# Low parts, last inversions and a prefetch moved around the end of attention, and a first projection done tile by tile

**Profiler page.** The page is one execution under the profiler, slowest core; times in us unless marked ns, Lnnn a source line. Parts: engine busy times, 40 slices in busy tenths (PEclk is TensorE's granted clock), DMA queues, the critical chain, the costliest instruction groups (busy, mean ns, idle before and its releaser), DMA issues.

```text
span 1082.5 us, 16667 instructions
## 1 busy us (share of the span) xinstructions
PE 1023.8 (95%) x5576; PEld 668.6 (62%) x5576; DVE 849.2 (78%) x1338; ACT 762.4 (70%) x1227; POOL 788.6 (73%) x454
## 2 busy tenths in 40 slices
PE   5969999999899999999999999999999898899998
PEld 4957655566455545655465655555555455788887
DVE  5768998798798888988998989898899893544343
ACT  2557887687787787888787888888788674453242
POOL 3242597989799988979999999999899776241300
PEclk9889999999999999999999999999999999899999
DMA  9552102110212120212021111121411016510000
GB/s 272 186 201 60 44 21 60 59 57 30 59 49 65 46 69 22 76 39 76 11 59 36 57 39 47 41 69 35 140 52 51 25 41 229 189 51 10 20 21 20
DMA packets 81477, 74.05 MB, mean 68 GB/s; under 512 B 21200, under 2 KB 69840, under 8 KB 81136
## 3 DMA queue, kind: packets, MB, share of 16 engines
q1 hardware_dynamic: 78448, 65.24, 19.7%
q0 software_dynamic: 1824, 5.91, 1.5%
q10 hardware_dynamic: 1120, 1.84, 0.5%
HBM read 40.71 MB, written 15.20 MB: 52 GB/s over the span
## 4 chain that ended last, share of the span: by engine, by line
PE 55%; POOL 16%; issue 7%; DVE 6%; DMA 4%; ACT 3%; SPq 1%; POOLq 0%; DVEq 0%; ACTq 0%
PE ps L1437 22%; PE ps L1474 14%; POOL acc L1668 12%; PE ps L396 6%; PE ps L416 3%; PE ps L339 3%; PE ps L1424 3%; POOL QL L593 2%; PE ps L1464 2%; PE ps L1453 2%; DVE ring L1526 1%; DMA Ls<-l_scratch 1%; DMA wt_lo_first<-ffn_scratch 1%; DVE top L1542 1%; ACT ring L1613 1%
## 5 line engine op out<-in xcount | busy, mean ns | idle before, releaser
L1668 POOL TENSOR_TENSOR acc<-acc,ring 128x1024 f32<-128x1024 f32 x203 | 487.2, 2400 | 33.0 <-ACT ring L1613 10.4
L1613 ACT ACTIVATE ring<-ring 128x1024 f32<-128x1024 f32 x272 | 288.2, 1062 | 94.6 <-DVE ring L1526 93.3
L1526 DVE TENSOR_TENSOR ring<-ring,ps 128x1024 f32<-128x1024 f32 x272 | 325.6, 1209 | 4.3 <-PE ps L1464 1.1
L1608 ACT ACTIVATE ring<-ps 128x512 f32<-128x512 f32 x544 | 295.1, 595 | 29.0 <-DVE top L1542 13.8
L1542 DVE TENSOR_TENSOR top<-ps,top 128x512 f32<-128x512 f32 x420 | 278.2, 687 | 32.7 <-PE ps L1437 21.3
L1474 PE MATMUL ps<-ring,KN 128*64 128x512 f32 x1088 | 266.7, 608 | 3.4 <-ACT Osb L1619 3.4
L1437 PE MATMUL ps<-QH,k_hi 128*128 128x512 f32 x544 | 240.2, 442 | 13.5 <-ACT ring L1608 11.6
L1437 PE MATMUL ps<-QL,k_hi 128*128 128x512 f32 x544 | 214.3, 394 | 0.0
L1437 PE MATMUL ps<-QH,k_lo 128*128 128x512 f32 x544 | 213.1, 392 | 0.0
L1437 PEld LDWEIGHTS ps<-QH,k_hi 128*128 128x128 f32 x544 | 102.6, 189 | 138.0 <-issue 75.2
L1474 PEld LDWEIGHTS ps<-ring,KN 128*64 128x64 f32 x1088 | 64.9, 136 | 114.7 <-issue 90.9
(11 more groups left out here) (197 smaller groups left out, 1294.7 us busy)
## 6 DMA issues: line engine op xcount, KB each, us to landing
XW<-XS SPq DMA_DIRECT2D x128, 64.0 KB, 1.9
Qf<-RS SPq DMA_DIRECT2D x128, 64.0 KB, 2.0
o_scratch<-Osb SPq DMA_DIRECT2D x32, 256.0 KB, 2.2
RB<-r_scratch SPq DMA_DIRECT2D x62, 128.0 KB, 2.9
outputs_first<-o_scratch SPq DMA_DIRECT2D x12, 512.0 KB, 6.8
RT<-in_rope_q_dram SPq DMA_DIRECT2D x15, 256.0 KB, 3.2
QS<-qt_scratch SPq DMA_DIRECT2D x14, 256.0 KB, 3.0
X<-in_L_attn_x_dram SPq DMA_DIRECT2D x4, 512.0 KB, 8.4
```

The lines of the kernel that those rows point to most:

```text
L1526: v.tensor_tensor(piece, piece, ps[:, MB:MB + 2, :], ALU.subtract).then_inc(shifted, 1)
L1608: e.activation(ring[:, PLACE[n], o, :], ps[:, bank_of("score", n, o), :], ACT.Copy).then_inc(copied, 1)
L1613: e.activation(piece, piece, ACT.Exp, scale=SCALE).then_inc(probs_ready, 1)
L1668: e.tensor_tensor(a, before, ring[:, PLACE[m], :, :], ALU.add).then_inc(probs_summed, 1)
```

**Starting point.**

| | before |
|---|---|
| median of 3 runs | 1080.93 us (1079.1 to 1084.91) |
| profiled execution, its own time | 1084.27 us |
| its span in the profile | 1082.5 us |
| mean granted TensorE clock | 0.984 |
| TensorE (PE) busy | 1023.8 us, 95% |
| VectorE (DVE) busy | 849.2 us, 78% |
| ScalarE (ACT) busy | 762.4 us, 70% |
| GpSimd (POOL) busy | 788.6 us, 73% |

**Reference program.**

```python
h = _layernorm(x, axis=-1) * (1 + ca) + sa
x = x + ga * _L0_attn_ref(h, wq_down, q_norm_w, wq_up, wq_rope, wkv_down, kv_norm_w, wkv_up, wk_rope, wo)
h = _layernorm(x, axis=-1) * (1 + cb) + sb
x = x + gb * _L0_ffn_ref(h, wq_gate, s_gate, wq_up, s_up, wq_down, s_down)

# in the attention
q_c  = _rmsnorm(x @ wq_down.T, q_norm_w)
kv_c = _rmsnorm(x @ wkv_down.T, kv_norm_w)
scores = jnp.einsum('bqhd,bkhd->bhqk', q, k) * scale      # q, k: 128 + 64 (rope) wide
probs = jax.nn.softmax(jnp.where(causal, scores, -jnp.inf), axis=-1)
out = jnp.einsum('bhqk,bkhv->bqhv', probs, v).reshape(bs, seq_len, H * VDIM)
return out @ wo.T

# the feed-forward
return _qlinear(_silu(_qlinear(x, wq_gate, s_gate)) * _qlinear(x, wq_up, s_up), wq_down, s_down)
```

**Patch.**

- On VectorE the low parts of the first chunk's outputs (`low_odd`) and of the output weights (`low_wvo`), eight operations, stood one at a time in slots of the loop. They now stand together behind the last shift.
- The last two inversions (jobs 30 and 31) stood at the end of VectorE's loop. They now stand behind the first chunk's norm.
- VectorE's low parts of the gate and up weights (`WTL`) stood ahead of the first residual and norm. They now stand behind the norm and those inversions. On ScalarE, the root of the first norm now stands ahead of the high parts of those weights.
- The first projection went over the pairs of heads with the four tiles inside. It now goes over the tiles with the pairs inside, and the first two tiles are signalled at the half.
- GpSimd's `prefetch_over_queries` (ten loads) stood behind its loop. It now stands in slot 271 of the loop, ahead of the normalisations of that slot.

```diff
@@ scalar
+        root(0)
         e.wait_ge(self.weights_landed, 32)
         for n in range(2):
             e.activation(self.WTH[:, n, :, :], self.WTF[:, n, :, :], ACT.Copy).then_inc(self.w_high, 1)
-        root(0)
         e.wait_ge(self.down_landed, 16)
@@ vector
+        add_and_measure(0)
+        norm_tokens(0)
+        invert_last()
         for n in range(2):
             e.wait_ge(self.w_high, n + 1)
             v.tensor_tensor(self.WTL[:, n, :, :], self.WTF[:, n, :, :], self.WTH[:, n, :, :].bitcast(F32), ALU.subtract).then_inc(self.w_low, 1)
-        add_and_measure(0)
-        norm_tokens(0)
@@ project_first
-        for g in range(PAIRS):
-            if g % G == 0:
-                k = g // G
-                if k % 2:
-                    e.wait_ge(self.out_low_odd, G * (k // 2 + 1))
-                else:
-                    e.wait_ge(self.out_low, self.BY_POOL.index((0, k)) + 1)
-            for b in range(CB):
+        for b in range(CB):
+            for g in range(PAIRS):
+                if b == 0 and g % G == 0:
+                    k = g // G
+                    if k % 2:
+                        e.wait_ge(self.out_low_odd, G * (k // 2 + 1))
+                    else:
+                        e.wait_ge(self.out_low, self.BY_POOL.index((0, k)) + 1)
                 last = self.project_pair(self.ps[:, 2 + b, 0:D], 0, b, g)
-                if g == PAIRS - 1 and b % 2:
-                    last.then_inc(self.projected, 1)
+            if b % 2:
+                last.then_inc(self.projected, 1)
@@ slots
-            LOWS = {OUTPUTS_AT + 4 * g + 4 + 2 * k: (g, k) for g in range(1, NG, 2) for k in range(G)}
-            WVO_LOWS = {WVO_AT + 3 + 3 * k: k for k in range(PAIRS // 2)}
+            LAST_SHIFT = WEIGH[-1] - 1
@@ VectorE's loop
                         for k in summed_in(n - 3):
+                            if k < TAIL:
+                                invert(k)
+                        if n == LAST_SHIFT:
+                            for k in range(PAIRS // 2):
+                                final.low_wvo(e, k)
+                            for g in range(1, NG, 2):
+                                for k in range(G):
+                                    final.low_odd(e, g, k)
+
+                    def invert_last():
+                        for k in range(TAIL, len(JOBS)):
                             invert(k)
-                        if n in LOWS:
-                            final.low_odd(e, *LOWS[n])
-                        if n in WVO_LOWS:
-                            final.low_wvo(e, WVO_LOWS[n])
-                    final.vector(e)
+
+                    final.vector(e, invert_last)
@@ GpSimd's loop
                         for m in weighed_in[n + 1]:
                             sum_probs(m)
+                        if n == STEPS - 1:
+                            prefetch_over_queries()
                         for k in summed_in(n - 6):
                             if k < TAIL:
                                 normalise(k)
                         if n in EVEN_LOWS:
                             final.low_outputs(e, 0, EVEN_LOWS[n])
-                    prefetch_over_queries()
```

More of the change, by code:

```diff
@@ L256, in low_wvo, with vector @@
         e.tensor_tensor(self.WVL[:, part, :], self.WVO[:, part, :], self.WVH[:, part, :].bitcast(F32), ALU.subtract).then_inc(self.wvo_low, 1)
-    def vector(self, e):
+    def vector(self, e, invert_last):
         v = self.nc.vector
```

**After the run.** The kernel now needs 1.4% more time.

The changed kernel takes 1098.89 us (median of 4 runs, 1097.06 to 1099.3) where the kernel before takes 1081.38 us (median of 4). The ratio is 1.0137 with a 95% interval of 1.011 to 1.0164: it is slower by 1.1 to 1.6%, some 12 to 18 us. The quotient of these two medians of four runs is 1.016; against the median of the 25 runs of the kernel before that were made with the experiments, 1083.47 us, it is 1.014.

The account below looks back on a forecast made before the run. It took the last attention jobs to be bound by a VectorE-ScalarE-TensorE loop, VectorE nearly saturated. 1080.9 + 5.5 + 1 + 4.1 + 1.6 = 1093.1, lowered for possible overlap to 1091.5 us; range 1085 to 1097 us.

Parts of the forecast that it names:

- The gain on VectorE: Last attention scores: moving the eight low-part operations out of VectorE's nearly saturated loop should gain 2.5 us.
- The hold-up of the turn: GpSimd slot 271: ten prefetch issues (7.0 us) delay job 28's normalisation, its store, job 29's sums and last shifts, to 902.7.
- the landing: Load that turns job 29's sums: under the prefetch's traffic it arrives about 5 us after the normalisation at 897.2.
- The net up to the first projection: Up to the first projection: 5.5 us later with the gain counted, plus about 1 us of clock, 6.5 us.
- The clock term: TensorE before the first projection: about 1 us lost to a lower clock after its idle time.
- The last stage: First projection's end to gate/up: late inversions delay the down weight, start at +24.6 instead of +20.5, 4.1 us lost.
- The second inversion: Last stage, VectorE: it needs a turn of sums behind the first inversion's store, some 4 us, so +9.3.
- The clock there: Gate and up in the last stage: some 1.6 us lost at the lower clock behind an idle stretch of 10 us.
- The sum: Whole kernel: 1080.9 + 5.5 + 1 + 4.1 + 1.6 = 1093.1 us.
- That discount: Whole kernel: some terms may overlap or be hidden, so 1091.5 us was said instead of 1093.1.
- The other side: SyncE's chains run quicker without competing loads, early norm returns 6 us: about 1076 us; faster by over 0.5%, chance 0.05.

**Why the prediction was right in direction and short in size.**

**The main cause.** The change is slower because ten loads (the prefetch) issued ahead of a 1.3 us normalisation on GpSimd held back the turn of job 29's sums, which is SyncE's load of them in the layout that VectorE inverts, and VectorE stood idle for 15.97 us in front of the last job's shifts. With the prefetch put back alone, the kernel went from 1.0137 to 0.9981 of the time before; with the prefetch left in its early slot and only the normalisation put ahead of it, to 1.0011. The second cause is the last two inversions behind the norm, which sent the down weight's load out 17 us later; with them put back alone it went to 1.0024.

**The gain on VectorE: right, too small.** What moving the eight low-part operations out of VectorE's loop gains was put at 2.5 us. No working was given for it. In the profiles of before and after the last scores came 7.3 us earlier (with the operations in the loop they came at 890.0 and 891.2 us in two profiles, without them between 882.3 and 885.8 us in six), and with only the low parts moved the kernel took 0.9937 of the time, 6.8 us less. In the loop the eight operations took 11.9 us (4.7 and 7.2), some of them over 2 us each beside GpSimd's; behind the last shift they took 6.1 us. The prediction valued VectorE's time at a fraction of what it was worth in a stretch (868 to 884 us) where that engine was busy for 15.4 of 16 us.

**The hold-up of the turn: right; the landing was mis-sized.** The path was as forecast: issues, normalisation, store, turn, inversion, shifts. The issues took 7.0 us as forecast. But the landing "about 5 us later" took 11.7 us. Five us is about what a turn takes under such traffic with no large store right in front of it: in the kernel before, two turns behind the prefetch took 6.2 and 5.4 us, the first of them while 406 GB/s were moved. Here SyncE issued a 256 KB store 0.5 us ahead of the turn, that store took 11.5 us itself, and both landed within a microsecond of each other, as the traffic of the prefetch ran out. The Trainium skill, "DMA: Bandwidth & Descriptors", section "Queues, rings and completion order", says that each DMA engine takes turns between its queues a packet at a time and takes the descriptors of one queue in order. By that rule the turn's descriptors are taken up only behind those of the store, and the two landings agree. The store alone doesn't do it: with the prefetch put back, a turn behind the same kind of store landed in 2.7 us. That the store adds some 5 us under the traffic is read from the rows (11.7 against 6.2 us); no run has this turn under the traffic without the store. The stretch from scores to shifts came out 14.8 us longer (20.8 against 6.0 us) where 7.7 had been forecast.

**The net up to the first projection: 6.5 us forecast, 9.3 us measured.** The too small gain and the too short landing offset each other in part: shifts began at 904.8 us where 902.7 was forecast. The clock term, 1 us, was about 1.7: eight matmuls of 512 columns took 3.64 us at the granted clock of 0.50 and 1.94 us in the kernel before.

**The last stage: right, somewhat too dark.** Gate and up were forecast 24.6 us behind the first projection's end, because the last inversions' stores and spreads hold back the load of the down weight, and came after 23.1 (20.1 before): a loss of 3.0 us instead of 4.1. The second inversion came 2.4 us behind the first, where 4 us had been given. That this load closes the chain was shown by putting the inversions back alone: the load left 17 us earlier and gate and up followed the projection directly. The clock there cost 2.1 us where 1.6 was said.

**The sum.** The terms gave 1093.1 us; the prediction then took 1.6 us off for terms that "may overlap". None did: each stands one behind the other on the same chain. That discount was the wrong step; the landing (11.7 us instead of 5) and the gain (7.3 us instead of 2.5) were the mis-sized terms. From the forecast of 1091.5 us to the measured 1098.9 us, just above the range of 1085 to 1097, it is 7.4 us. The discount is 1.6 of them, the terms come to 14.4 instead of 12.2 us, which is 2.2, and the new median of the kernel before is 0.5. The last 3.1 us are in no term: the medians differ by 17.5 us and the profiled spans by 14.3, and the profiled run of the kernel before, 1084.27 us, lay 2.9 us above its median. That the too small gain and the too short landing had opposite signs was luck; the landing by itself would have put the time some 5 us further above the forecast.

**The other side.** The early norm was to give 6 us back if SyncE's chains ran quickly. With the prefetch and the inversions both put back, and the early norm kept, gate and up came 4.2 us earlier behind the first projection's start than with the low parts moved alone, and the lower clock took 1.8 us of that back. The kernel took 0.9929 of the time, not separable from 0.9937.

**What to carry to other kernels.**

Moving an issue of loads earlier in an engine's program moves everything behind it later. Look at what the next compute instruction of that engine releases, and at what stands behind *that* in the next engine's program; here 1.3 us of work behind 7 us of issues left VectorE idle for 16 us, two engines further on, and exchanging two neighbours took it away. In the same way, before an operation is moved back as not urgent, follow its result through the issuing engine's queue: the inversions were not urgent, but the load of a weight stood behind their stores.

Test the parts of a bundle one at a time, and then in pairs. This one held a gain of 6.8 us and two losses whose size hung on each other: 10 to 17 us for the early prefetch and 6 to 12 us for the late inversions. It also held a gain that neither the prediction nor the change collected: wherever the last inversions stood in the loop, early loads shortened the stretch from the first projection's start to the end of gate and up by 6 to 7 us (41.7 against 48.5 us, and 40.8 against 46.9 us). The kernel that takes all of it, with the normalisation ahead of the early prefetch and the inversions in the loop, was not run.

**What the runs showed of the hardware.**

- A 4 KB transfer took 11.7 us from issue to landing while 376 GB/s were moved and a 256 KB store of the same queue was in front of it. With the loads issued later, behind the same kind of store, it took 2.7 us; under the loads (406 GB/s) and with no large store right in front of it, 6.2 us.
- Idle time on TensorE costs twice: after 16 us of it, the granted clock was 0.50 and eight matmuls took 3.64 instead of 1.94 us; after 11 us, gate and up took 18.8 instead of 16.6 us.
- A subtraction of 128 x 512 on VectorE took between 0.64 and 2.44 us in the loop, where GpSimd was adding or normalising in SBUF, and 0.6 us each in a row behind the last shift, also while GpSimd issued loads. Two subtractions of 128 x 1536 took 3.4 us in most runs, but 6.12 us with the prefetch moved alone, where GpSimd made low parts beside them. The Trainium skill, "SBUF — State Buffer", section "SBUF: two separate sides", says that a VectorE operation with two SBUF inputs and a GpSimd operation that reads SBUF share a pair of ports, which the one that starts first holds to its end. The traces agree: the long ones are those that began beside a GpSimd operation, and the one of 2.05 us ended 0.6 us behind the end of GpSimd's (838.68 and 838.12 us).
